# Attention score products in pairs of slots, the transposed product one slot off in its rows, and a pipeline of fewer steps

## The chip, the cores and the metric

The kernel runs on all eight cores of one Trainium2 chip. Each core computes the attention part for all 32 batch elements, since a later normalisation needs statistics over the whole batch, and the feed-forward part for its own four. The metric is the device time in microseconds of the slowest core. Before the change it is 402.56 us in the median of three runs (401.74 to 403.58).

An engine is one of TensorE (PE, matrix products), VectorE (DVE), ScalarE (ACT), GpSimd (POOL) and SyncE (SP, which here only issues transfers). They run side by side and wait for each other through semaphores.

## The reference, cut to what matters

```python
# x: (32, 128, 128); ctx: (32, 120, 128)
qkv = x @ w_qkv.T                                # q, k: 16 heads x 2 maps of width 4
lam = exp(sum(lq1 * lk1)) - exp(sum(lq2 * lk2)) + LAMBDA_INIT
a1, a2 = softmax(q1 @ k1.T * scale) @ v, softmax(q2 @ k2.T * scale) @ v
o  = rms_norm(a1 - lam * a2) * sub_norm_w * (1 - LAMBDA_INIT)
x  = layernorm(x + o @ w_proj.T + b_proj)
x  = layernorm(x + softmax(x @ ctx.T) @ ctx)
x  = layernorm(x + ffn(x))                       # batch statistics, top-8 of keys, gelu
```

## The kernel before, in words

The attention part is a software pipeline written out by hand. `for i in range(STEPS)` runs over 44 steps, and inside a step `for c in range(SLOTS)` over eight slots. Every engine has its own copy of this double loop, with `if c == ...` and `b = i - lag` telling which part of which batch element it does where. So the order of the instructions on each engine is fixed by these numbers alone. Nothing is reordered later, and an instruction that waits holds all that stand behind it on its engine.

One batch element `b` takes this way:

- TensorE projects to q, k, v (L1243). ScalarE and VectorE split q and k into three bf16 parts each (`qk_parts`, `qk_rest`), GpSimd makes the lowest part (L481, L482), and SyncE transposes both by DMA into `q4` and `k4` (L389).
- The 32 maps of scores are computed four at a time: a slot `k` is four score products on 32 rows of the array (L1212), into one of the two banks `s_bank[k % 2]`. VectorE reads the maximum of each row (L802). All maxima of `b` go, split in two (`nm_parts`), through TensorE (nmT, L1252), ScalarE and a DMA into spare rows of `q4`.
- Then the transposed product (L1218) gives the scores with the maximum already subtracted, keys on the partitions, and ScalarE takes the exponential into `p32` (L610). `AT_S`, `AT_MAX`, `AT_ST`, `AT_EXP` say at which slot of the whole run batch 0 begins with each of these. `stream(start, i, c)` gives the batch and slot `k`.
- `weigh` multiplies with v (L1161), ScalarE copies (`pv_s`), `turn_back` transposes (L1173), VectorE divides by the sums (`rs`, `oa`) and takes the difference of the two maps (`od`, L857). GpSimd squares (`osq`), VectorE sums (`oss`), ScalarE and GpSimd make the root (`lnv`, `guess`, `newton`) and GpSimd the normalised `on`.
- Projection (`proj`), residual sum and statistics (`y1`, `st1`, `mv1`), GpSimd's power for the deviation (`rstd1`), `x1`; cross-attention (`s2`, `nmax2`, `p2`, `pv2`), the same again (`y2`, `st2`, `mv2`, `rstd2`, `x2`), its transpose x2T and the statistics `xstats` over channels (L873). In the trace the digits are left out: y, st, mv, rstd, x.

With the last `xstats` the batch statistics are known, and the second part begins: top-8 search, one-hot products, gelu-weighted sums. Its weight preparation is done inside the first part's last steps: `fold_keys` (two groups of 16 products) and `own_products` (eight groups of two), with `gelu` behind them on ScalarE.

Two more things on TensorE. In the first steps it has little to do, and products of zeros (`keep_busy` in `spare`, L1084, and the one at L1207) are put between. And two score-like products on different groups of 32 rows run at the same time: score slot `k` and transposed slot `k - 1` are interleaved one by one.

## Time and profile before

| | |
|---|---|
| median of 3 runs | 402.56 us |
| profiled execution | 404.11 us, its span 401.8 us (slowest core, 7) |
| spans of the eight cores | 393.6 to 401.8 us |
| TensorE, VectorE, ScalarE, GpSimd busy | 82%, 83%, 66%, 51% of the span |
| costliest group | row maxima on VectorE, 256 x 676 ns = 171.7 us |
| next | exponentials on ScalarE, 256 x 615 ns = 148.7 us |

The cores do the same work; their spans differ chiefly by when the first transfers land. A time "at 160.78" is in us from the first instruction of core 7. Durations of neighbours on one engine overlap a little: the next may start about 0.08 us ahead of the end of the one before on VectorE. So the cost of an operation in a full queue is the distance from its start to the next one's start, and the rows are read in that way.

### The profile page before, as it was taken

How to read it: one execution, taken by the hardware profiler on the slowest of the kernel's cores; microseconds unless marked ns; L12 is line 12 of the kernel's file. 1: busy time of each engine (PE TensorE's matmuls, PEld its weight loads, DVE VectorE, ACT ScalarE, POOL GpSimd, SP SyncE). 2: the span in 40 equal slices, each digit the busy share in tenths (PEclk: the TensorE clock that was granted, in tenths of full speed). 3: DMA queues.
4: the chain of work that ended last, by engine and by line, in shares of the span. 5: the costliest groups of instructions: out<-in, count | busy, mean ns of one | idle time of the engine just before them, and what ended most of it. 6: DMA issues, size and time to landing. Idle time of an engine off the chain costs nothing.

```text
span 401.8 us, 13418 instructions; the slowest of 8 cores (393.6 to 401.8 us)
## 1 busy us (share of the span) xinstructions
PE 331.4 (82%) x4815; PEld 207.1 (52%) x4815; DVE 333.8 (83%) x1123; ACT 266.0 (66%) x761; POOL 206.0 (51%) x593
## 2 busy tenths in 40 slices
PE   8699999999999999999999999999988720035664
PEld 3344545556555565555555655565676500034564
DVE  5278878999999999999999999996555599998593
ACT  3425879899988998899889998888622541014220
POOL 1112245566777678767777677867752210652200
PEclk9899989999999999999999999999957875555856
DMA  2984954565679745654564447610000300000000
GB/s 67 195 138 91 130 109 81 119 110 113 96 127 95 124 88 116 123 111 88 108 124 107 93 99 120 69 29 3 2 2 0 105 0 1 0 4 5 2 10 22
DMA packets 91817, 30.38 MB, mean 76 GB/s; under 512 B 76008, under 2 KB 91368, under 8 KB 91624
## 3 DMA queue, kind: packets, MB, share of 16 engines
q1 hardware_dynamic: 91608, 29.45, 39.9%
q8 instruction: 40, 0.66, 0.7%
q14 instruction: 25, 0.20, 0.2%
q10 hardware_dynamic: 144, 0.07, 0.1%
HBM read 11.94 MB, written 0.26 MB: 30 GB/s over the span
## 4 chain that ended last, share of the span: by engine, by line
PE 54%; ACT 14%; DVE 12%; issue 12%; POOL 4%; DMA 2%; SPq 1%; POOLq 0%; DVEq 0%; ACTq 0%
PE psum L1212 14%; PE psum L1161 9%; ACT qk_parts L556 6%; ACT p L610 5%; PE psum L1243 5%; PE psum L1173 4%; PE psum L1218 3%; PE psum L1274 3%; PE psum L1237 2%; PE psum L1084 2%; DVE nmax L802 2%; PE psum L1330 2%; DMA bias_t<-in_L_attn_b_proj 2%; PE psum L1256 2%; DVE top L920 1%
## 5 line engine op out<-in xcount | busy, mean ns | idle before, releaser
L802 DVE TENSOR_REDUCE nmax<-psum 128x4 f32<-128x512 f32 x256 | 171.7, 676 | 10.2 <-PE psum L1212 8.9
L610 ACT ACTIVATE p<-psum 128x512 f32<-128x512 f32 x256 | 148.7, 615 | 16.1 <-PE psum L1218 15.3
L1212 PE MATMUL psum<-k,q 32*128 32x128 bf16 x1024 | 91.2, 215 | 8.5 <-ACT p L610 4.7
L1218 PE MATMUL psum<-q,k 32*128 32x128 bf16 x1024 | 94.3, 217 | 0.6 <-ACT p L610 0.5
L1212 PEld LDWEIGHTS psum<-k,q 32*128 32x128 bf16 x1024 | 55.6, 92 | 71.1 <-issue 34.7
L1161 PE MATMUL psum<-p,vp 128*32 128x256 f32 x1024 | 69.5, 389 | 0.2 <-ACT p L610 0.2
L1218 PEld LDWEIGHTS psum<-q,k 32*128 32x128 bf16 x1024 | 56.4, 93 | 3.6 <-ACT p L610 2.0
L481 POOL TENSOR_TENSOR qk_parts<-qk_rest,qk_parts 128x128 bf16<-128x128 f32 x32 | 14.6, 455 | 68.3 <-ACT qk_parts L556 68.3
L556 ACT ACTIVATE qk_parts<-psum 128x384 bf16<-128x384 f32 x64 | 27.9, 489 | 24.7 <-PE psum L1243 24.5
L1161 PEld LDWEIGHTS psum<-p,vp 128*32 128x32 f32 x1024 | 26.8, 109 | 18.4 <-ACT p L610 0.8
L1243 PE MATMUL psum<-w_qkv,xT_all 128*128 128x384 f32 x64 | 27.9, 518 | 0.0
L556 ACT ACTIVATE qk_parts<-qk_rest 128x256 bf16<-128x256 f32 x64 | 24.4, 461 | 3.8 <-DVE qk_rest L840 3.8
L1330 PE MATMUL psum<-yhi,xhot 64*64 64x16 f16 x384 | 10.6, 194 | 18.8 <-POOL ylo L268 12.5
L1084 PE MATMUL psum<-idle 128*128 128x512 bf16 (+1 forms) x76 | 22.1, 408 | 1.3 <-POOL idle L428 1.3
L873 DVE BATCH_NORM_STATS2 xstats<-psum 128x6 f32<-128x128 f32 x32 | 9.5, 297 | 16.4 <-ACT p2T L556 14.5
L556 ACT ACTIVATE pv_s<-psum 128x512 f32<-128x512 f32 x32 | 20.4, 638 | 2.3 <-PE psum L1161 2.3
L524 POOL TENSOR_TENSOR cand<-top 128x512 f32<-128x512 f32 x2 | 8.9, 4456 | 24.3 <-DVE top L920 24.3
L1173 PE MATMUL psum<-ident_p,pv_s 128*128 128x128 f32 x128 | 21.0, 286 | 0.1
L1330 PEld LDWEIGHTS psum<-yhi,xhot 64*64 64x64 f16 x384 | 9.9, 141 | 19.5 <-issue 19.4
L556 ACT ACTIVATE wsb<-psum 64x512 f32<-64x512 f32 x12 | 7.5, 627 | 17.5 <-PE psum L1330 14.2
L475 POOL TENSOR_TENSOR rstd<-ve,neg_half 128x1 f32<-128x1 f32 x32 | 17.7, 552 | 0.0
L499 POOL TENSOR_TENSOR rstd<-ve,neg_half 128x1 f32<-128x1 f32 x32 | 17.6, 551 | 0.0
(180 smaller groups left out, 738.8 us busy)
## 6 DMA issues: line engine op xcount, KB each, us to landing
xT_all<-in_xT SPq DMA_DIRECT2D x8, 256.0 KB, 3.7
x_all<-in_x SPq DMA_DIRECT2D x8, 256.0 KB, 3.8
cT_all<-in_ctxT SPq DMA_DIRECT2D x8, 240.0 KB, 3.7
c_all<-in_ctx SPq DMA_DIRECT2D x8, 240.0 KB, 3.6
wq_s<-in_L_ffn_w_q SPq DMA_DIRECT2D x16, 64.0 KB, 2.5
iota_t<-const_iota SPq DMA_DIRECT2D x1, 1024.0 KB, 4.8
gel<-in_L_ffn_key_in SPq DMA_DIRECT2D x4, 128.0 KB, 7.0
k<-qk_parts SPq DMA_TRANSPOSE x32, 3.3
```

The source lines that it names most:

```text
L475: nc.gpsimd.tensor_tensor(rstd1[:, :], ve1[:, :], neg_half[:, 0:1], ALU.pow).then_inc(s1["rstd1_ok"], 1)
L499: nc.gpsimd.tensor_tensor(rstd2[:, :], ve2[:, :], neg_half[:, 0:1], ALU.pow).then_inc(s1["rstd2_ok"], 1)
L556: copy = lambda o, i: nc.scalar.activation(o, i, ACT.Copy)
L610: nc.scalar.activation(p32[:, k, :], st_bank[k % 2][:, :], ACT.Exp, scale=SCALE).then_inc(s1["exp_ok"], 1)
L802: nc.vector.tensor_reduce(nmax[b % 2][:, MC * k:MC * k + MC], s_bank[k % 2][:, :].rearrange("q (g k) -> q g k", g=MC), AX.X, ALU.max, nega ...
L1084: mm(bank[1][:, 0:n], idle[:, 0:128], idle[:, 0:n], start=True, stop=True)
L1161: last = mm(pv_bank[VW * g:VW * g + VW, 2 * T * (n // 2):2 * T * (n // 2) + 2 * T], values[:, at:at + VW], p32[:, 2 * n:2 * n + 2, T * g:T ...
L1173: last = nc.tensor.transpose(turned_at(m), pv_s[:, m, :], ident_p[:, :])
L1212: last_s = mm(s_bank[at % 2][:, cols], q4[scored % DEEP][rows, slot, :], k4[scored % DEEP][rows, slot, :], start=True, stop=True)
L1218: last_st = mm(st_bank[k % 2][:, cols], k4[b % DEEP][rows, slot, :], q4[b % DEEP][rows, slot, :], start=True, stop=True)
L1243: mm(qkv_ps, xT_all[b // CHUNK % RING][:, b % CHUNK, :], w_qkv[:, :], start=True, stop=True).then_inc(s1["qkv_ps"], 1)
L1330: last = mm(o, xhot[p][CA * a:CA * a + CA, t // 2, :, t % 2], y[p][CA * a:CA * a + CA, t // 2, :, t % 2], start=(n == 0), stop=(n == 1))
```

## The change

The same operations are done on the same tiles, in another order:

- **Slots in pairs.** Other work of TensorE now stands only behind the odd slots (c = 1, 3, 5, 7). Before, it stood behind c = 0, 2, 4, 5 and 7. `AT_S` and `AT_MAX` become 14, `AT_ST` and `AT_EXP` 30. Score slot `k` and transposed slot `k` then stand in the same slot of the run.
- **Swapped rows.** Since both would use the same 32 rows of the array, the transposed product takes its rows from `turned_slot(k)` (0 and 1 swapped, 2 and 3 swapped, ...), and its exponential goes to `p32[:, turned_slot(k), :]`.
- **Shorter lags.** 41 steps instead of 44: proj at i - 6 (was i - 7), s2 at i - 7 (was 9), pv2 at i - 8 (was 11), x2T and xstats at i - 9 (was 12). `fold_keys` comes at steps B + 2 and B + 3 (was B + 4, B + 5), `own_products` at B + 5 to B + 8, the first `gelu` at B + 6 (was B + 9).
- **VectorE** has rs, oa, od each behind another maximum, and y1, nmax2, st1, y2, oss in one group. **GpSimd** is reordered, with osq between the two parts of the second normalisation. Q is split, made and transposed ahead of K.
- **Banks**: several small results lie in other PSUM banks. xstats no longer waits for p2T, and x2T, proj and turn_back share bank 1.
- **More zero products**: behind each odd slot from 14 to 29 four of them (512, 256, 512, 256 columns) for two slots, five more at slot 19, six more at slot 29, three behind each odd slot up to step 4, and one ahead of each even slot in steps 5 to 8.

```diff
-        LAST1 = 12
-        LATE = B + 6
+        LAST1 = 9
+        LATE = B + 2
...
-        AT_S, AT_MAX, AT_ST, AT_EXP = 18, 19, 35, 36
+        AT_S, AT_MAX, AT_ST, AT_EXP = 14, 14, 30, 30
...
+        def turned_slot(k):
+
+            return k + 1 - 2 * (k % 2)
...
-                            rows, slot = map_rows(k), MC * (k // MC) + s
+                            rows, slot = map_rows(turned_slot(k)), MC * (k // MC) + s
...
+                b = i - 9
+                if live(b):
+
+                    pool.wait_ge(s1["mv2_ok"], b + 1)
+                    nc.gpsimd.tensor_scalar(ve2[:, :], mv2[:, 1:2], EPS, 1.0, ALU.add, ALU.mult).then_inc(s1["ve2_ok"], 1)
+                    nc.gpsimd.tensor_scalar(nmu2[:, :], mv2[:, 0:1], -1.0, 0.0, ALU.mult, ALU.add).then_inc(s1["nmu2_ok"], 1)
+                    pool.wait_ge(s1["ve2_ok"], b + 1)
+                    wait(pool, s1["x2_late"], b - X2_LATE)
+                    nc.gpsimd.tensor_tensor(rstd2[:, :], ve2[:, :], neg_half[:, 0:1], ALU.pow).then_inc(s1["rstd2_ok"], 1)
+                b = i - 5
+                if live(b):
+
+                    pool.wait_ge(s1["od_ok"], b + 1)
+                    wait(pool, s1["oss_ok"], b)
+                    nc.gpsimd.tensor_tensor(osq[:, :, 0:E], od_heads(b), od_heads(b), ALU.mult).then_inc(s1["osq_ok"], 1)
+                b = i - 9
+                if live(b) and b < X2_LATE:
+                    pool.wait_ge(s1["nmu2_ok"], b + 1)
+                    pool.wait_ge(s1["rstd2_ok"], b + 1)
+                    nc.gpsimd.tensor_scalar(x2_of(b), y2[:, :], nmu2[:, :], rstd2[:, :], ALU.add,
+                                            ALU.mult).then_inc(s1["x2_ok"], 1)
...
                         dve.wait_ge(s1["x2T_ps"], b + 1)
-                        wait(dve, s1["p2T_ok"], upto(i - 10))
                         nc.vector.bn_stats(xstats[:, b, :], x2T_ps).then_inc(s1["xst_ok"], 1)
...
                 if i == B + 6:
-                    folded_keys()
-                if i == B + 9:
                     nc.scalar.preload_act_table_set("gelu_and_others")
                     gelu(0)
...
+                at = SLOTS * i + c
...
+                if AT_S <= at < AT_ST and c % 2 == 1:
+                    keep_busy(512, 256, 512, 256)
+                if at == AT_S + 5:
                     keep_busy(512, 512, 512, 512, 512)
+                if at == AT_ST - 1:
+                    keep_busy(512, 512, 512, 512, 512, 512)
+                if AT_ST <= at < 5 * SLOTS and c % 2 == 1:
+                    keep_busy(512, 512, 512)
...
-            FOLD_AT = {B + 4: [0], B + 5: [1]}
+            FOLD_AT = {B + 2: [0], B + 3: [1]}
...
+            WEIGH_AT = {3: (0,), 5: (1,), 7: (2, 3)}
...
+                    b = i - 5
+                    if c == 1 and live(b):
+                        wait(pe, s1["y1_ok"], upto(i - 7))
+                        wait(pe, s1["xst_ok"], upto(i - 10))
+                        wait(pe, s1["x2T_ok"], min(i - 10 + 1, OWN))
+                        turn_back(b)
+                    b = i
+                    if c == 1 and live(b):
+                        if first_of_chunk(b):
+                            pe.wait_ge(xT_in[b // CHUNK % RING], loads_of(b))
+                        wait(pe, s1["rest_ok"], b)
+                        wait(pe, s1["y2_ok"], upto(i - 9))
+                        wait(pe, s1["p2_ok"], upto(i - 8))
+                        mm(qkv_ps, xT_all[b // CHUNK % RING][:, b % CHUNK, :], w_qkv[:, :], start=True, stop=True).then_inc(s1["qkv_ps"], 1)
+                    if live(i - 4):
+                        for n in WEIGH_AT.get(c, ()):
+                            weigh(i - 4, n)
```

TensorE around the projection of a steady step, before. L1212 are score products and L1218 transposed ones, one slot being four of each:

```order
L1218 MATMUL psum<-q,k 128x128
L1212 MATMUL psum<-k,q 128x128
L1218 MATMUL psum<-q,k 128x128
L1237 MATMUL psum<-c_all,p2T 128x128
L1243 MATMUL psum<-w_qkv,xT_all 128x384
L1212 MATMUL psum<-k,q 128x128
L1218 MATMUL psum<-q,k 128x128
```

The same place now, between slot 3 and slot 4 of a batch:

```order
L1218 MATMUL psum<-q,k 128x128
L1212 MATMUL psum<-k,q 128x128
L1218 MATMUL psum<-q,k 128x128
L1229 MATMUL psum<-ident_h,nm_parts 64x128
L1178 MATMUL psum<-ident_p,pv_s 128x128 x4
L1244 MATMUL psum<-w_qkv,xT_all 128x384
L1212 MATMUL psum<-k,q 128x128
L1218 MATMUL psum<-q,k 128x128
```

pv2 has left the projection's side, and nmT and the four transposes of turn_back have come to it.

VectorE around xstats in a steady step, before (L802 is a row maximum, the two st the statistics of y1 and y2, the mv their result):

```order
L802 TENSOR_REDUCE nmax<-psum 128x4
L851 BN_AGGR mv<-st 128x2
L862 TENSOR_REDUCE oss<-osq 128x16
L867 RECIPROCAL rs<-sum 128x1
L802 TENSOR_REDUCE nmax<-psum 128x4
L873 BN_STATS xstats<-psum 128x6
L785 RECIPROCAL rs<-psum 128x32
L802 TENSOR_REDUCE nmax<-psum 128x4
L815 TENSOR_TENSOR y<-psum,x_all 128x128
```

And now (L810 is the row maximum, L884 and L805 are st and mv of y2, L784 is rs of the heads):

```order
L810 TENSOR_REDUCE nmax<-psum 128x4
L875 BN_AGGR mv<-st 128x2
L810 TENSOR_REDUCE nmax<-psum 128x4
L880 BN_STATS xstats<-psum 128x6
L884 BN_STATS st<-y 128x6
L805 BN_AGGR mv<-st 128x2
L810 TENSOR_REDUCE nmax<-psum 128x4 x2
L784 RECIPROCAL rs<-psum 128x32
L810 TENSOR_REDUCE nmax<-psum 128x4
L789 TENSOR_TENSOR oa<-psum,rs 128x256
```

Between xstats and rs there are now st and mv side by side and two maxima. The last two of the listed maxima around rs are those of slots 3 and 4.

GpSimd in a steady step, before:

```order
L449 TENSOR_TENSOR on<-od,orstd 128x128
L458 CAST nm_parts<-nmax 128x4x8
L460 TENSOR_TENSOR nm_parts<-nmax,nm_parts 128x4x8
L466 TENSOR_TENSOR osq<-od 128x16x8
L471 TENSOR_SCALAR ve<-mv 128x1
```

And now (L441 to L445 and L456 are the second normalisation):

```order
L441 TENSOR_SCALAR ve<-mv 128x1
L442 TENSOR_SCALAR nmu<-mv 128x1
L445 TENSOR_TENSOR rstd<-ve,neg_half 128x1
L451 TENSOR_TENSOR osq<-od 128x16x8
L456 TENSOR_SCALAR x_pass<-y,nmu,rstd 128x128
L472 CAST nm_parts<-nmax 128x4x8
L474 TENSOR_TENSOR nm_parts<-nmax,nm_parts 128x4x8
```

osq, which waits for od, has moved to between the deviation and x2 (`x_pass`).

## Rows read from the trace of the kernel before

**Rows 1.** Busy time by stretches, core 7: stretch and its length, then each engine.

```profile
96.50:250.50 154.00, 148.00 (x2142) 89.27 (x2137) 145.80 (x416) 139.67 (x422) 111.18 (x343) 1.00 0.58 107
...
273.50:317.20 43.70, 39.54 (x286) 29.33 (x287) 22.73 (x95) 23.94 (x71) 23.37 (x76) 0.80 0.08 26
```

**Rows 2.** Timeline of VectorE, a steady step: start us, length us, engine, line, operation.

```profile
165.93 0.30 DVE L873 BATCH_NORM_STATS2 xstats<-psum 128x6 f32<-128x128 f32 x1 [0.41 <-ACT p2T L556]
...
166.41 0.63 DVE L802 TENSOR_REDUCE nmax<-psum 128x4 f32<-128x512 f32 x1
...
168.26 0.68 DVE L802 TENSOR_REDUCE nmax<-psum 128x4 f32<-128x512 f32 x1
168.86 0.28 DVE L823 BATCH_NORM_STATS2 st<-y 128x6 f32<-128x128 f32 x1
169.06 0.67 DVE L802 TENSOR_REDUCE nmax<-psum 128x4 f32<-128x512 f32 x1
```

**Rows 3.** Timeline of TensorE, the same steps.

```profile
160.78 0.81 PE L1243 MATMUL psum<-w_qkv,xT_all 128*128 128x384 f32 x2
161.53 0.22 PE L1212 MATMUL psum<-k,q 32*128 32x128 bf16 x1
...
163.31 0.21 PE L1212 MATMUL psum<-k,q 32*128 32x128 bf16 x1 [0.17 <-ACT p L610]
...
163.64 0.24 PE L1252 MATMUL psum<-ident_h,nm_parts 128*64 128x128 bf16 x1
163.81 0.33 PE L1256 MATMUL psum<-ident,on 128*128 128x128 f32 x1
...
165.11 0.66 PE L1173 MATMUL psum<-ident_p,pv_s 128*128 128x128 f32 x4
...
168.92 0.81 PE L1243 MATMUL psum<-w_qkv,xT_all 128*128 128x384 f32 x2
```

**Rows 4.** Timeline of TensorE, the start.

```profile
18.46 0.39 PE L1212 MATMUL psum<-k,q 32*128 32x128 bf16 x4
...
19.96 0.39 PE L1212 MATMUL psum<-k,q 32*128 32x128 bf16 x4
...
20.71 0.39 PE L1212 MATMUL psum<-k,q 32*128 32x128 bf16 x4
...
34.78 0.23 PE L1218 MATMUL psum<-q,k 32*128 32x128 bf16 x1
```

**Rows 5.** Timeline of VectorE, the start and step 10.

```profile
20.39 0.69 DVE L802 TENSOR_REDUCE nmax<-psum 128x4 f32<-128x512 f32 x1 [0.73 <-PE psum L1212]
...
78.25 0.68 DVE L802 TENSOR_REDUCE nmax<-psum 128x4 f32<-128x512 f32 x1
```

**Rows 6.** Groups by line, GpSimd: count, busy us, mean ns of one, idle before.

```profile
L466 POOL TENSOR_TENSOR osq<-od 128x128 f32<-128x128 f32 x32 | 12.8, 399 | 7.1 <-DVE od L857 7.1
...
L503 POOL TENSOR_SCALAR x_pass<-y,nmu,rstd 128x128 f32<-128x128 f32 x21 | 9.4, 447 | 3.8 <-POOL rstd L499 3.8
```

**Rows 7.** Timeline of VectorE, the end of the attention part.

```profile
272.85 0.68 DVE L802 TENSOR_REDUCE nmax<-psum 128x4 f32<-128x512 f32 x1
...
307.60 0.29 DVE L846 BATCH_NORM_STATS2 st<-y 128x6 f32<-128x128 f32 x1
307.93 0.18 DVE L851 BATCH_NORM_AGGREGATE mv<-st 128x2 f32<-128x6 f32 x1
...
316.93 0.30 DVE L873 BATCH_NORM_STATS2 xstats<-psum 128x6 f32<-128x128 f32 x1 [1.87 <-PE psum L1268]
```

**Rows 8.** Timeline of TensorE, the same part: last weighing and first fold.

```profile
287.68 0.64 PE L1161 MATMUL psum<-p,vp 128*32 128x256 f32 x8 [0.17 <-ACT p L610]
...
289.98 1.88 PE L1133 MATMUL psum<-keys_t,wq_s 128*128 128x32 f32 x16
```

**Rows 9.** Timeline of ScalarE, the same part.

```profile
311.16 1.28 ACT L680 ACT_TABLE_LOAD   x1
312.45 1.09 ACT L595 ACTIVATE gel<-psum 128x512 f32<-128x512 f32 x2
```

More of the change, by code:

```diff
@@ L644, in _ @@
                             [T, MAPS, 3, HD])).then_inc(s1["hi_ok"], 1)
+                    if c == 3 and live(b):
                         copy(vp[b % 6][:, :, 0:E], qkv_ps[:, 2 * D:3 * D].rearrange("p (h e) -> p h e", e=E)).then_inc(s1["v_ok"], 1)
-                    if c == 5 and live(i - 5):
-                        weighted_values(i - 5)
-                    if c == 6 and live(b):
+                    if c == 3:
+                        for lag, ps in ((6, "oT_ps"), (7, "x1T_ps"), (8, "p2T_ps")):
+                            if live(i - lag):
+                                act.wait_ge(s1[ps], i - lag + 1)
+                        if live(i - 6):
+                            copy(oT[:, :], oT_ps).then_inc(s1["oT_ok"], 1)
+                        if live(i - 7):
+                            copy(x1T[:, :], x1T_ps).then_inc(s1["x1T_ok"], 1)
+                        if live(i - 8):
+                            wait(act, s1["pv2_ps"], i - 8)
+                            copy(p2T[:, :], p2T_ps).then_inc(s1["p2T_ok"], 1)
+                    b = i
+                    if c == 5 and live(b):
                         act.wait_ge(s1["rest_ok"], b + 1)
@@ new lines, in _ @@
+                    b = i - 7
+                    if c == 7 and live(b):
+                        act.wait_ge(s1["nmax2_ok"], b + 1)
+                        wait(act, s1["y2_ok"], upto(i - 8))
+                        nc.scalar.activation(p2[:, :], s2_ps, ACT.Exp, bias=nmax2[:, :],
+                                             accum_out=sum2[:, :]).then_inc(s1["p2_ok"], 1)
+                    b = i - 9
+                    if c == 7 and 0 <= b < OWN:
+                        act.wait_ge(s1["xst_ok"], b + 1)
+                        copy(x2t_own[:, b, :], x2T_ps).then_inc(s1["x2T_ok"], 1)
@@ L1228, in _ @@
+                    b = i - 7
+                    if c == 5 and live(b):
+                        if first_of_chunk(b):
+                            pe.wait_ge(rows_in[b // CHUNK % RING], rows_of(b))
+                        pe.wait_ge(s1["x1T_ok"], b + 1)
+                        mm(s2_ps, x1T[:, :], cT_all[b // CHUNK % RING][:, b % CHUNK, :], start=True, stop=True).then_inc(s1["s2_ps"], 1)
+                    b = i - 8
+                    if c == 5 and live(b):
                         if first_of_chunk(b):
```

380 lines of the change are left out of this document (160 added, 220 removed).

## The prediction

> **What bounds the kernel now.** I read the table by stretches first, then a steady step on VectorE and TensorE, then the start and the end of the attention part. From 96.5 to 250.5 us the granted clock is full, TensorE is busy 96%, VectorE 95%, ScalarE 91% [rows 1]: no engine has room, so what counts is which waits close the loop of a step. The stretch of 154 us holds 18.9 steps of 8.13 us (the step is that from one row maximum to its like; the projection starts at 160.78 and at 168.92, [rows 3]). VectorE's busy time is 145.80/18.9 = 7.70 us a step, idle 0.43. Nearly all of that idle time is one place, 0.41 us before xstats, which waits for ScalarE's copy p2T [rows 2]. After the last maximum (272.85 + 0.68 = 273.5) come 43.4 us up to the last xstats at 316.93 [rows 7], with the clock at 0.80 on average [rows 1]. In them a few batches go through a long chain of small dependent operations. The rest, 85 us, isn't touched by the change.
>
> **The start, -1.1 us.** The first score product stands at 18.46, the first transposed one at 34.78: 17 slots [rows 4]. What comes ahead of 18.46 (w_in, the transposes of the keys) hangs on the same transfers and copies as now, so I leave it. After: 16 slots. A slot with its two zero products takes 0.75 now (19.96 to 20.71, [rows 4]). In pairs one change between kinds of product goes, about 0.1 us a slot: 16 x 0.65 = 10.4. To it come 11 wide zero products ahead of the first transposed product, at an estimated 0.21 (2.3), two projections at 0.75 (1.5), nmT 0.2, and some 0.8 in which the second slot of a pair waits for a maximum: 15.2, the first transposed product at 33.7. With fewer zero products hidden under maxima it could be 34.8, with more 33.2.
>
> **Steps 4 to 8, about 0.** Each step now gets further zero products: in step 4 three wide ones after each pair, in 5 to 8 one ahead of every pair. TensorE then sets step 4 at 8.2 us. For steps 5 to 8 I go round the loop described below without the operations that don't exist yet: 7.3, 7.8, 7.9, 8.1. That puts score slot 62 (in order of all batches) on VectorE at 77.2; now it starts at 78.25 [rows 5]. So the lead of 1.1 us stays and is neither made larger nor spent. This counts core 7's phase at the lower clock (0.97 on average from 34.8 to 96 in the same table) as gone.
>
> **A steady step.** In the new order slots 3 and 4 of a batch have the largest block between them on TensorE: nmT, four turn_back transposes, the projection. And slot 3 may start only when maximum 1 is read, since both use one bank. So I cut the loop at the end of maximum 1.
> Leg A, to the start of maximum 4: hop to TensorE 0.09 (estimated, half way between 0.05 and 0.14), slot 3 0.33 (163.31 to 163.64), nmT 0.17, turn_back 0.50 (0.66 long less 0.27 for the last one's own length, plus 0.11), projection 0.75 (160.78 to 161.53) [rows 3], then slot 4's first product to VectorE's start 0.43 (19.96 [rows 4] to 20.39 [rows 5]): 2.27. Beside it VectorE does xstats and rs, 0.48 together (165.93 to 166.41), st 0.20, mv 0.09 (estimated from its length in [rows 7] less the 0.08 by which neighbours overlap), two maxima at 0.60 [rows 2]: 1.97. Here a dependent pair becomes adjacent, st then mv. Adjacent they stand 0.33 apart (307.60 to 307.93, [rows 7]), spread ones 0.20 (168.86 to 169.06, [rows 2]): 0.13 more, 2.1 in all. VectorE is ready 0.2 us before slot 4 is. The new wait is there.
> Leg B, maximum 4 to the end of maximum 1: all other VectorE work, 7.70 - 1.97 = 5.73, plus 0.08 by which an end lies behind the next start: 5.81. Small waits for s2 and pv2, which TensorE ends within 0.1 us of their turn: 0.07.
> Sum 8.15 against 8.13. The wait for p2T goes, and the wait for slot 4, the adjacent pair and the ties eat it. Bounds: 7.8 if TensorE never holds VectorE (7.70 + 0.13), 8.5 if every tie falls against it. I take 8.15, because each of its terms has a row. Times 23 steps (9 to 31).
>
> The Trainium skill (VectorE: DVE Perf Modes, The DRAIN you can't avoid) says that a semaphore after every VectorE operation costs nothing beyond the pipe flush, so dependent neighbours would cost no more than spread ones. The 0.33 against 0.20 of [rows 2, 7] disagrees, and the measurement decides. By the rule the lower bound would be 7.7 instead of 7.8, and spreading would earn nothing.
>
> **The last steps, -3.8 us with all above.** After slot 62: 23 x 8.15 + 7.9 (step 32, no projection) + 2.5 = 197.9, so the last maximum starts at 275.1, ends at 275.8: 2.3 later than now, although slot 62 came 1.1 earlier. The reason is that today's steps 10, 11 and 32, 33 are lighter than 8.13 and the new ones reach full load at step 9.
> From there TensorE: two and a half steps of transposed products without scores, 14.9 us (6.1 a step: four pairs at 0.55, weighing 2.1, the small products 1.8), and the first fold inside them, 1.9 (1.88, [rows 8]): the last weighing ends 16.8 after the last maximum. Now it's 288.3 - 273.5 = 14.8 [rows 7, 8]. Then the second fold 1.9, and the last batch's chain. Its some 30 operations, mostly of 0.2 to 0.4 us like those in [rows 7], come to an estimated 15.7 us with hops (turn_back to on 5, to x1 4, to p2 2.5, to x2 and xstats 4). One new obstacle: ScalarE's gelu of the first pair now stands ahead of the last p2T copy: table load 1.28, four gelus at 0.5 (two take 1.09) [rows 9], of which about 3 us are exposed. Together 37.4 behind the last maximum, against 43.4. Today's 28.6 from the last weighing to xstats has three more steps in it, each a round through all engines, with folds and own products on TensorE between. xstats at 313.2: -3.7.
> Profiled execution: 404.1 (span 401.8 and 2.3 around it) - 3.7 = 400.4. The median of the runs is 402.56, 1.55 below the profiled one, so 398.9; I say 399.0.
>
> **Rivals.** (1) VectorE alone sets the step: slot 4 is ready in time. For it: leg A leads by only 0.2. Against: TensorE is itself busy 148.00/18.9 = 7.8 us a step [rows 1]. 7.85 x 23, 6.9 less: 392.
> (2) Slower: the chain at slots 5 to 7. On GpSimd x2 stands behind osq, which waits for od of the same step. Then TensorE's x2T waits for x2, and proj, s2, pv2 and VectorE's y1 wait behind it. od ends 1.87 after maximum 4 starts; hop 0.07, osq 0.40, x2 0.45 [rows 6], hop 0.1: x2T 2.9 to 3.0, y1 0.6 to 0.7 later, at 3.5 to 3.7; its turn on VectorE is 3.45. It decides from 0.05 us on. With 0.25 there and ScalarE's pv_s late for turn_back by 0.05: 8.45, 6.9 more, 406. For it: GpSimd has waits of 0.08 between its dependents; against: it has 1 us of slack a step elsewhere.
> (3) Several of the near ties above (s2, pv2, x1T behind x1 on GpSimd, turn_back behind pv_s) each turn into a wait of 0.05: 8.30, 3.5 more, 402.5. For it: four engines in order, each within 0.1 us of another.
> (4) The end keeps its 28.6 us behind the last weighing, because it's latency and not steps: 16.8 + 28.6 = 45.4 instead of 37.4, 8.0 more, 407. Against: three rounds do go.
>
> **How the numbers follow.** Forecast 0.42, rival 1 0.13, rival 2 0.17, rival 3 0.18, rival 4 0.10. No change is 400.5 to 404.6 (0.5%, what can be told apart). The forecast spreads 396 to 402: 0.36 of it is faster, 0.06 the same. Faster 0.36 + 0.13 + 0.01 = 0.50; same 0.06 + 0.16 + 0.02 = 0.24; slower 0.26. The range takes in both bounds of the step within 8 in 10: 7.85 on one side (392), 8.45 or the long end on the other (407.5).
>
> **What would show it.** The wait before xstats gone; in its place 0.1 to 0.3 us before the maximum behind rs, released by the score products; steady steps of 8.1 to 8.2; the first transposed product at 33.7 on a core that starts like core 7; xstats to its end 37 us behind the last maximum, with p2T behind the gelus. Wrong if the steady step is under 7.95 or over 8.3, if x2T waits for GpSimd in most steps, or if the end is not 4 us shorter.

## The result: 3.8% slower, and the profile after

| | median | runs | profiled execution | slowest span |
|---|---|---|---|---|
| before | 402.15 us | 4 | 404.1 us | 401.8 us (core 7) |
| after | 417.27 us | 4 | 416.19 us | 414.2 us (core 0) |

The ratio is 1.038, with a 95% interval of 1.0345 to 1.0415. I forecast 399.0 us in a range of 391.5 to 408, so the forecast has the wrong sign and the time lies outside the range.

To see where the 15 us are, I cut each core's span at marks that both kernels have: the first score product, score slot 62, the last maximum, the last weighing, the last xstats. Each mark is a start time in the timeline; the table has the median over the eight cores of the profiled execution. The last column is what the prediction's own steps come to on the same marks. (The prediction counts to the end of the last weighing, 0.38 behind the start of its last product in the kernel before; its 17.5 and 20.6 are 17.1 and 21.0 on these marks.)

| stretch (us) | before | after | predicted |
|---|---|---|---|
| start of the span to first score product | 17.5 | 17.6 | as before |
| first score product to first transposed product | 16.3 | 14.9 | 15.2 |
| first score product to slot 62 | 58.3 | 61.4 | 58.7 |
| slot 62 to last maximum | 194.5 | 204.0 | 197.9 |
| last maximum to last weighing | 15.1 | 18.1 | 17.1 |
| last weighing to last xstats | 27.6 | 28.5 | 21.0 |
| last xstats to the end | 83.5 | 82.5 | as before |
| floor of a steady step / mean of steps 12 to 29 | 8.13 / 8.16 | 8.44 / 8.49 | 8.15 |

Against the prediction three stretches are much too long: 2.7 us in the ramp, 6.1 in the steady steps, 7.5 in the last chain. The last weighing is 1.0 late in the median, 0.5 on the cores with the full clock (17.6). The start and the first transposed product came as forecast.

Busy time by stretches of the changed kernel, core 0. Columns as in [rows 1], whose two lines answer to the first and to the second and third here.

```profile
96.50:250.50 154.00, 137.57 (x2037) 80.35 (x2034) 143.71 (x397) 133.93 (x399) 106.20 (x328) 1.00 0.57 105
284.30:303.50 19.20, 17.90 (x200) 10.65 (x196) 8.78 (x36) 12.67 (x35) 9.07 (x28) 0.91 0.01 2
303.50:331.10 27.60, 16.07 (x85) 12.13 (x78) 10.63 (x47) 9.81 (x30) 10.12 (x35) 0.81 0.07 24
```

VectorE is busy 143.71 of 154 us (93%), TensorE 137.57 (89%, from 96%): with the same granted clock of 1.00, both have more idle time than before. So something holds them both. The list of waits on core 0 shows candidates (who waits for whom, us in total, times, longest); for the whole run, the first of them is 19.4 us in 41 waits, and was 8.9 in 11 in the kernel before:

```profile
DVE nmax L810 <- PE psum L1212: 19.4, 41, 2.7
...
DVE nmax L854 <- PE psum L1295: 8.6, 30, 1.1
...
PE psum L1272 <- POOL x_pass L456: 6.6, 21, 0.4
...
PE psum L1212 <- DMA q<-nmT: 2.5, 3, 1.3
```

The wait of xstats for p2T (0.41 a step, [rows 2]) is gone, as forecast. In its place stand a wait of the maximum for score products, one of nmax2 for pv2, and one of x2T for GpSimd. One steady step on VectorE shows where (start, length, operation, idle time before it):

```profile
171.19 0.69 DVE L810 TENSOR_REDUCE nmax<-psum 128x4 f32<-128x512 f32 x1 [0.24 <-PE psum L1212]
...
174.69 0.29 DVE L849 TENSOR_TENSOR y<-psum,x_all 128x128 f32<-128x128 f32 x1
175.21 0.28 DVE L854 TENSOR_REDUCE nmax<-psum 128x1 f32<-128x120 f32 x1 [0.22 <-PE psum L1295]
175.41 0.28 DVE L858 BATCH_NORM_STATS2 st<-y 128x6 f32<-128x128 f32 x1
175.61 0.34 DVE L865 SCALAR_TENSOR_TENSOR y<-psum,rs,x 128x128 f32<-128x128 f32 x1
...
176.75 0.66 DVE L810 TENSOR_REDUCE nmax<-psum 128x4 f32<-128x512 f32 x1
...
177.53 0.28 DVE L884 BATCH_NORM_STATS2 st<-y 128x6 f32<-128x128 f32 x1
177.85 0.18 DVE L805 BATCH_NORM_AGGREGATE mv<-st 128x2 f32<-128x6 f32 x1
```

The same step on TensorE, then GpSimd's osq and x2:

```profile
168.95 0.23 PE L1212 MATMUL psum<-k,q 32*128 32x128 bf16 x1 [0.27 <-DVE nmax L810]
...
169.28 0.24 PE L1229 MATMUL psum<-ident_h,nm_parts 128*64 128x128 bf16 x1
169.55 0.63 PE L1178 MATMUL psum<-ident_p,pv_s 128*128 128x128 f32 x4
170.02 0.81 PE L1244 MATMUL psum<-w_qkv,xT_all 128*128 128x384 f32 x2
170.76 0.23 PE L1212 MATMUL psum<-k,q 32*128 32x128 bf16 x1
...
174.13 0.30 PE L1272 MATMUL psum<-ident,x_pass 128*128 128x128 f32 x1 [0.30 <-POOL x_pass L456]
...
174.71 0.39 PE L1295 MATMUL psum<-c_all,p2T 120*128 120x128 f32 x2
```

```profile
173.15 0.40 POOL L451 TENSOR_TENSOR osq<-od 128x128 f32<-128x128 f32 x1 [0.24 <-DVE od L796]
173.54 0.45 POOL L456 TENSOR_SCALAR x_pass<-y,nmu,rstd 128x128 f32<-128x128 f32 x1
```

Leg A of the prediction runs from the end of maximum 1 to maximum 4. The same maximum 1 of the next step ends at 176.75 + 0.66 = 177.41; one step of 8.52 earlier it ended at 168.89. From there slot 3, nmT, turn_back, projection and slot 4 follow each other without a gap, and maximum 4 starts at 171.19: 2.30, predicted 2.27. Leg B, from 171.19 to 177.41, is 6.22, predicted 5.88. That is where the step is longer, and the rows suggest by what: x2T should start at 173.83 behind the weighing and waits 0.30 for x2, which stands behind osq on GpSimd. y1 starts 3.50 after maximum 4 instead of 3.45, and nmax2 waits another 0.22 until pv2, the last product of TensorE's block, is done.

### The profile page after: what moved, and what is told of

Same layout as the page of the kernel before. It is cut to its first block, busy times and chain, and to the rows that moved or that the text cites. A ratio compares the mean times of both kernels' runs of the same rounds, so it can differ in the third digit from the quotient of the medians.

```text
span 414.2 us, 13469 instructions; the slowest of 8 cores (412.1 to 414.2 us)
## 1 busy us (share of the span) xinstructions
PE 319.2 (77%) x4827; PEld 194.1 (47%) x4835; DVE 337.3 (81%) x1124; ACT 268.3 (65%) x761; POOL 206.0 (50%) x592
## 4 chain that ended last, share of the span: by engine, by line
POOL 25%; DVE 21%; PE 21%; issue 17%; ACT 7%; DMA 4%; SPq 3%; POOLq 0%; DVEq 0%; ACTq 0%
DVE nmax L810 3%; PE psum L1212 3%; ACT p L611 3%; POOL rstd L445 3%; POOL rstd L507 3%; DMA q<-nmT 3%; PE psum L1166 3%; DVE topi L929 3%; POOL on L497 2%; POOL x L511 2%; PE psum L1084 2%; SPq L390 2%; POOL x_pass L456 2%; PE psum L1272 2%; DMA k<-qk_parts 2%
## 5 line engine op out<-in xcount | busy, mean ns | idle before, releaser
L810 DVE TENSOR_REDUCE nmax<-psum 128x4 f32<-128x512 f32 x256 | 167.5, 678 | 19.7 <-PE psum L1212 19.4
L611 ACT ACTIVATE p<-psum 128x512 f32<-128x512 f32 x256 | 144.5, 618 | 25.5 <-PE psum L1218 25.2
L1212 PE MATMUL psum<-k,q 32*128 32x128 bf16 x1024 | 87.1, 216 | 16.2 <-DVE nmax L810 9.7
L1218 PE MATMUL psum<-q,k 32*128 32x128 bf16 x1024 | 86.9, 217 | 0.5 <-ACT p L611 0.2
L1212 PEld LDWEIGHTS psum<-k,q 32*128 32x128 bf16 x1024 | 56.3, 92 | 65.9 <-DVE nmax L810 48.3
L1166 PE MATMUL psum<-p,vp 128*32 128x256 f32 x1024 | 76.0, 392 | 0.0
L1218 PEld LDWEIGHTS psum<-q,k 32*128 32x128 bf16 x1024 | 55.5, 93 | 2.7 <-ACT p L611 1.9
L557 ACT ACTIVATE qk_parts<-psum 128x384 bf16<-128x384 f32 x64 | 27.9, 489 | 19.6 <-PE psum L1244 16.3
L481 POOL TENSOR_TENSOR qk_parts<-qk_rest,qk_parts 128x128 bf16<-128x128 f32 x64 | 28.0, 458 | 13.7 <-ACT qk_parts L557 13.7
L1244 PE MATMUL psum<-w_qkv,xT_all 128*128 128x384 f32 x64 | 26.3, 492 | 0.0
L488 POOL TENSOR_TENSOR newton<-oss,guess 128x16 f32<-128x16 f32 x32 | 7.1, 222 | 37.9 <-ACT guess L657 37.9
L472 POOL CAST nm_parts<-nmax 128x32 bf16<-128x32 f32 x32 | 6.8, 212 | 36.8 <-DVE nmax L810 36.8
L1178 PE MATMUL psum<-ident_p,pv_s 128*128 128x128 f32 x128 | 20.6, 284 | 1.3 <-issue 0.5
L451 POOL TENSOR_TENSOR osq<-od 128x128 f32<-128x128 f32 x32 | 12.9, 404 | 17.1 <-DVE od L796 17.1
L445 POOL TENSOR_TENSOR rstd<-ve,neg_half 128x1 f32<-128x1 f32 x32 | 17.7, 554 | 0.0
```

The lines of the kernel that those rows point to most:

```text
L445: nc.gpsimd.tensor_tensor(rstd2[:, :], ve2[:, :], neg_half[:, 0:1], ALU.pow).then_inc(s1["rstd2_ok"], 1)
L481: nc.gpsimd.tensor_tensor(v[:, n, :, at, :], qk_rest[b % 2][:, n, :, :], v[:, n, :, MID_AT, :], ALU.subtract).then_inc(s1["lo_ok"], 1)
L557: copy = lambda o, i: nc.scalar.activation(o, i, ACT.Copy)
L611: nc.scalar.activation(p32[:, turned_slot(k), :], st_bank[k % 2][:, :], ACT.Exp, scale=SCALE).then_inc(s1["exp_ok"], 1)
L810: nc.vector.tensor_reduce(nmax[b % 2][:, MC * k:MC * k + MC], s_bank[k % 2][:, :].rearrange("q (g k) -> q g k", g=MC), AX.X, ALU.max, nega ...
L1166: last = mm(pv_bank[VW * g:VW * g + VW, 2 * T * (n // 2):2 * T * (n // 2) + 2 * T], values[:, at:at + VW], p32[:, 2 * n:2 * n + 2, T * g:T ...
```

## Experiments

All edits are made to the changed kernel unless the text says otherwise. The stretches quoted are medians over the eight cores, on the marks of the table above. Ratios are against runs of the kernel before on the same chip.

**x2_first.** x2 ahead of osq on GpSimd.

```diff
                 b = i - 5
-                if live(b): ... osq ...
                 b = i - 9
                 if live(b) and b < X2_LATE: ... x2 ...
+                b = i - 5
+                if live(b): ... osq ...
```

> The changed kernel with one edit: on GpSimd x2 of batch i-9 stands ahead of osq of batch i-5 instead of behind it; nothing else moves. Theory (the chain at slots 5 to 7): in the steady steps x2T waits 0.30 for x2, behind it proj, s2 and pv2 are late, and VectorE loses 0.13 ahead of y1 and 0.22 ahead of nmax2. With the edit x2T no longer waits, both losses go, the step falls from 8.45 to 8.15; 24 steps of 0.3: 7 us less, about 410. Rival (the block of nmT, turn_back and projection between score slots 3 and 4 is what holds VectorE): the same 0.35 reappears as a longer idle time ahead of maximum 4 (0.24 becomes 0.5 to 0.6), the step stays at 8.4 and the time at 416 to 417. Second rival (near ties cost wherever they are): half of it, step 8.30, 413.5.

Measured: 415.21 us, 1.0298 (1.0227 to 1.037). This interval overlaps that of the changed kernel, so the total alone shows little; the stretches do. The floor of the steps fell from 8.44 to 8.10, their mean only to 8.30, the figure of the second rival, and slot 62 to the last maximum from 204.0 to 198.9. In a step at the floor (core 3) no wait is shown at y1 and nmax2 any more, and what is left is the forecast wait of leg A, 0.17:

```profile
224.20 0.65 DVE L810 TENSOR_REDUCE nmax<-psum 128x4 f32<-128x512 f32 x1
...
227.07 0.69 DVE L810 TENSOR_REDUCE nmax<-psum 128x4 f32<-128x512 f32 x1 [0.17 <-PE psum L1212]
...
230.46 0.28 DVE L849 TENSOR_TENSOR y<-psum,x_all 128x128 f32<-128x128 f32 x1
230.77 0.28 DVE L854 TENSOR_REDUCE nmax<-psum 128x1 f32<-128x120 f32 x1
...
232.32 0.66 DVE L810 TENSOR_REDUCE nmax<-psum 128x4 f32<-128x512 f32 x1
```

The theory holds for a step at the floor. Leg A is here 227.07 - 224.85 = 2.22 and leg B 232.98 - 227.07 = 5.91, the 5.88 of the prediction. y1 starts 3.39 after maximum 4 where it was 3.50, and nmax2 0.31 after y1 where it was 0.52: these 0.32 are nearly all by which leg B was too long, and x2's place was their price. The first rival is out, since the wait ahead of maximum 4 did not grow.

But 0.15 of the 0.34 is missing in the mean step. Core 3's list of waits shows one that is longer than before the edit (it was 5 waits of 2.5 us in all on this core, now 9 of 5.3):

```profile
PE psum L1212 <- DMA q<-nmT: 5.3, 9, 1.0
```

And of the 5.1 us that the steps gained, 1.7 are lost again between the last maximum and the last weighing, 19.8 instead of 18.1. The granted clock falls there on seven cores instead of four, and the slowest core, 4, takes 23.1.

**pv2_first.** On TensorE behind slot 5: s2 and pv2 ahead of x2T and proj.

> The changed kernel with one edit on TensorE behind slot 5: s2 and pv2 are issued ahead of x2T and proj instead of behind them. Theory (x2T's wait for GpSimd is charged twice on VectorE): s2 and pv2 now end before x2 is ready, so nmax2's 0.22 of waiting goes; x2T starts without a wait but 0.15 later than now, and proj and y1 with it. Net 0.1 a step: 8.35, about 2.5 us less, 414.7. If nmax2's wait is no part of the loop: 417, within 1. If y1 is what decides: 0.15 a step more, 420.5.

Measured: 419.15 us, 1.0423 (1.0341 to 1.0505): not told apart from the changed kernel by its time. The stretch of the steady steps is: 201.5 instead of 204.0, floor 8.28, mean 8.38. nmax2's waits went from 30 of 8.6 us to one of 0.7, while y1 now waits 0.19 in a step. So nmax2's wait was part of the loop, worth 0.1 to 0.17 a step, and the expectation of 8.35 is about right. The 2.5 us are not in the total; behind the last maximum 0.6 us more were spent, and single steps of the profiled execution are longer, up to 9.3.

**sp_order.** SyncE's queue shows a late transfer of nmT. After, then before (SPq: issue on SyncE's queue):

```profile
167.19 1.25 SPq L390 DMA_TRANSPOSE q<-qk_parts  x1
...
170.50 1.48 SPq L345 DMA_DIRECT2D c_all<-in_ctx  x1
172.03 0.62 SPq L397 DMA_DIRECT2D q<-nmT  x1
```

```profile
165.37 0.63 SPq L396 DMA_DIRECT2D q<-nmT  x1
```

nmT's copy ends at 170.41 in the first and at 165.34 in the second. Before, the queue was waiting for it; now two transposes, a w_q load and a piece (of ctx, `c_all`) stand in front of it.

```diff
             for i in range(STEPS):
                 ... nmT(i - 3) ...
+                if i > 0: later_loads(i - 1); the pieces of i - 1
                 ... transposes of q and k (i) ...
-                later_loads(i); the pieces of i
```

> The changed kernel with one edit on SyncE's queue: the transfer of nmT is issued ahead of the loads of that step (w_q and the pieces of x, xT, ctx, ctxT) instead of behind them. In the trace of the changed kernel nmT is copied at 170.41 and its transfer issued at 172.03, because two transposes, a w_q load and a piece stand in front of it; in the kernel before it was issued 0.03 behind its copy. Theory (nmT's transfer lands late for the transposed products of slot 6 in some steps, and these are the steps above the floor of 8.45): the steps of 8.5 to 9.2 outside steps 9 to 12 fall to 8.45, the sum over all steps is 1 to 2 us less, about 415.7. Rival (these steps are longer because of something else, the load on the DMA engines itself): within 0.5 of 417.3.

Measured: 418.89 us, 1.0429 (1.038 to 1.0477); floor 8.44, mean 8.48. The time and the median stretch (203.9) are as without the edit, so the gain that was forecast fell out. The mechanism is half there: the waits for nmT's transfer are gone (3 of 2.5 us on core 0), and with them the single steps of 8.8 to 9.4 that three cores had; the steps of 8.53 stayed. With the loop of 8.44 the late transfer is covered in all but a few steps.

**x2_sp_nmt** and **x2_sp.** x2_sp is x2_first and sp_order together. x2_sp_nmt also moves nmT's product into TensorE's wait behind slot 7:

```diff
-                    b = i - 3
-                    if c == 1 and live(b): ... nmT product ...
+                    b = i - 2
+                    if c == 7 and live(b): ... nmT product ...
```

> The changed kernel with three edits: x2 ahead of osq on GpSimd, nmT's transfer ahead of the loads on SyncE, and on TensorE the product nmT of batch i-2 behind slot 7 instead of batch i-3 behind slot 1. Theory (with x2 in time, the block between slots 3 and 4 is what VectorE waits for, 0.17 us in each step at the floor of 8.11, and nmT is 0.14 to 0.17 of that block; behind slot 7 it lies in TensorE's wait for maximum 0): the floor falls to 7.95 to 8.0, the steps of 8.3 to 8.5 in the middle of the trace with x2 alone go, the last maximum starts 5 to 6 us earlier than in that run; time 409 to 410. Rival (another loop of nearly the same length, through the transposed products' exponentials and pv_s, holds the step): the floor stays at 8.1, and only the middle steps get shorter: 412.5. Against both: the last part of 46 to 50 us behind the last maximum could grow by what the steps save.

> The changed kernel with two edits: x2 ahead of osq on GpSimd, nmT's transfer ahead of the loads on SyncE (nmT's product stays behind slot 1). With x2 alone the floor of the steps was 8.10 and their mean (steps 12 to 29) 8.30; with these two and nmT's product moved it was 8.05 and 8.07. SyncE's edit without x2 changed nothing (8.44 and 8.48, as in the changed kernel). Theory (once x2 is in time, the step is short enough that nmT's transfer, issued up to 2.1 us late, comes late for slot 6): the waits of TensorE for that transfer go (9 waits, 5.3 us on core 3 with x2 alone), mean step 8.12, time 410 to 411. Rival (the middle steps of 8.3 to 8.5 went because nmT's product moved): mean step 8.3, time as with x2 alone, 415.

Measured: with all three edits 408.84 us, 1.0183 (1.013 to 1.0235), floor 8.05, mean 8.07, slot 62 to the last maximum 195.0. Without the nmT move 411.68 us, 1.0242 (1.0173 to 1.0311), floor 8.10, mean 8.13. On core 3 the waits for nmT's transfer are gone. So SyncE's order is worth 0.17 a step once x2 is in time (8.30 to 8.13), and next to nothing before that. The nmT move brings 0.06 more in the mean step; the totals with and without it overlap. The wait ahead of maximum 4 is indeed gone, but nmax2 now waits, on core 3:

```profile
166.81 0.69 DVE L812 TENSOR_REDUCE nmax<-psum 128x4 f32<-128x512 f32 x1
...
170.19 0.28 DVE L851 TENSOR_TENSOR y<-psum,x_all 128x128 f32<-128x128 f32 x1
170.62 0.28 DVE L856 TENSOR_REDUCE nmax<-psum 128x1 f32<-128x120 f32 x1
```

Maximum 4 at 166.81 has no wait ahead of it any more; from y1 to nmax2 it is 0.43 (0.40 in most steps), where x2_first has 0.31 at its floor and pv2_first 0.21. The floor was forecast at 7.95 to 8.0, and this new wait of about 0.1 is what it misses by.

**before_xst.** An edit to the kernel before: xstats and rs behind the maximum of slot 0 instead of ahead of it.

```diff
-                    if c == 0 and live(i - 6): head_sums(i - 6)
                     ... maximum of slot c ...
+                    b = i - 13
+                    if c == 0 and live(b) and b < B - 1: ... xstats ...
+                    if c == 0 and live(i - 6): head_sums(i - 6)
                     ...
-                    b = i - 12
-                    if c == 7 and live(b): ... xstats ...
```

> The kernel before with one edit on VectorE: xstats of batch i-13 and rs stand behind the maximum of slot 0 instead of xstats of batch i-12 ahead of rs and that maximum (the last batch keeps its old place). Theory (VectorE's idle time of 0.41 a step is only the wait for p2T's copy, with work that is ready behind it): the maximum takes the idle time, the step falls from 8.13 to 7.85 or so, 22 steps: 5 to 6 us less, about 397. Rival (TensorE, busy 7.8 us a step, or the loop through its blocks is as tight): the idle time moves to the next maximum, the step stays within 0.05 and the time within 1 us of 402.5. This tells whether the wait that the change takes away in its own way was worth anything.

Measured: 399.55 us, 0.9948 (0.9917 to 0.9978), 0.5% faster and the fastest of all kernels here. The step is 7.94 to 7.95 in the mean on all cores, 0.19 shorter, and slot 62 to the last maximum 190.4 instead of 194.5. VectorE no longer waits ahead of xstats in these steps; its rows of before are in [rows 2], and these are now core 3's:

```profile
161.99 1.28 DVE L800 TENSOR_REDUCE nmax<-psum 128x4 f32<-128x512 f32 x2
163.19 0.29 DVE L807 BATCH_NORM_STATS2 xstats<-psum 128x6 f32<-128x128 f32 x1
163.39 0.34 DVE L785 RECIPROCAL rs<-psum 128x32 f32<-128x32 f32 x1
```

So the wait that the change takes away was real, and one edit of order won 0.19 of its 0.41, where 0.28 was forecast. y1 now waits about 0.08 and the maximum behind oa 0.07. Of the 4.1 us of the steps only about 2 are in the total, where 5 to 6 were forecast; where the others went is open.

**late_folds** and **late_gelu.** The two terms of the end that I had priced. late_folds puts both folds two steps later, with the copy of the folded keys and the first own products one step later. late_gelu puts the table load and the first gelus one step later (`i == B + 7`), and all own products of the second pair behind the last step. The edit of late_folds, cut to the folds:

```diff
-            FOLD_AT = {B + 2: [0], B + 3: [1]}
+            FOLD_AT = {B + 4: [0], B + 5: [1]}
```

> The changed kernel with the two folds of the keys (16 products, 1.9 us) after steps 36 and 37 instead of 34 and 35, the copy of the folded keys one step and the first own products one step later. Theory (the first fold stands in front of the last transposed products, the second between the last weighing and its turn_back): the last weighing comes 1.9 sooner and turn_back of the last batch 0.6 sooner again, and the folds then lie in TensorE's idle time of 3 us a round: 2.5 us less, 414.7. Rival (in the last steps a round of 7.5 us goes through ScalarE, GpSimd and VectorE in a fixed order, and TensorE is not in it): the last weighing comes sooner but the rounds take it back, 416.5.

> The changed kernel with the table load and the four gelus of the first pair on ScalarE one step later, so behind the copy p2T of the last batch, and the second pair's own products on TensorE all after the last step. Theory: p2T's copy of the last batch starts 2.6 us sooner (324.7 instead of 327.25 counted on core 0), and pv2, y2, x2 and the last xstats follow: 2.5 us less, 414.7. Rival (the gelus then stand in front of the copies of the score products behind xstats, and what was won is lost there): within 0.5 us of 417.

Measured: late_folds 418.84 us, 1.0387 (1.0322 to 1.0453). On cores whose clock stays at 1.0 the last weighing comes 17.0 to 17.1 behind the last maximum instead of 17.6, so 0.5 and not 1.9 sooner, and the stretch behind it grew by 0.5. The rival holds in this: what came sooner is taken back behind it. TensorE's idle time in the stretch went from 1.27 to 1.95 us, so part of the fold had only filled idle time.

late_gelu 420.23 us, 1.0417 (1.0352 to 1.0483). From the last weighing to the last xstats it is 26.3 instead of 28.5, close to the 2.5 forecast, and from there to the end 85.2 instead of 82.5. ScalarE in the changed kernel (core 0), then with the edit (core 2):

```profile
324.03 1.28 ACT L679 ACT_TABLE_LOAD   x1
...
327.25 0.31 ACT L557 ACTIVATE p2T<-psum 120x128 f32<-120x128 f32 x1
```

```profile
324.18 0.28 ACT L557 ACTIVATE p2T<-psum 120x128 f32<-120x128 f32 x1 [0.68 <-PE psum L1262]
...
330.68 0.60 ACT L596 ACTIVATE gel<-psum 128x512 f32<-128x512 f32 x1 [2.84 <-PE psum L1147]
```

The copy p2T follows p2 directly now (21.3 behind the last weighing, 23.8 without the edit), but the gelus of the second pair start only at 330.68, since their products also moved; the end pays for it. So of the 3 us that I counted for the gelus 2.2 are really there, and can't be had by this move.

**tail_pool.** The kernel x2_sp_nmt, with GpSimd's order changed from step 33 on:

```diff
+                if i - 6 < X1_LATE: newton ... on (i - 5), then ve1, nmu1, rstd1 (i - 6)
+                else: ve1, nmu1, rstd1 (i - 6), then newton ... on (i - 5)
```

It tests what sets a round in the last steps. One such round of the changed kernel, core 0, from y1 to y1: VectorE, ScalarE (guess), GpSimd, VectorE, TensorE, VectorE.

```profile
309.92 0.29 DVE L849 TENSOR_TENSOR y<-psum,x_all 128x128 f32<-128x128 f32 x1 [0.99 <-PE psum L1277]
310.85 0.28 DVE L854 TENSOR_REDUCE nmax<-psum 128x1 f32<-128x120 f32 x1 [0.63 <-PE psum L1295]
...
312.07 0.22 ACT L657 ACTIVATE guess<-lnv 128x16 f32<-128x16 f32 x1
...
312.36 0.22 POOL L488 TENSOR_TENSOR newton<-oss,guess 128x16 f32<-128x16 f32 x1 [3.24 <-ACT guess L657]
...
315.53 0.55 POOL L445 TENSOR_TENSOR rstd<-ve,neg_half 128x1 f32<-128x1 f32 x1
...
316.11 0.35 DVE L829 TENSOR_SCALAR x_pass<-y,mv,rstd 128x128 f32<-128x128 f32 x1 [0.71 <-POOL rstd L445]
...
316.85 0.64 PE L1277 MATMUL psum<-w_pt,oT 128*128 128x128 f32 x2
...
317.52 0.29 DVE L849 TENSOR_TENSOR y<-psum,x_all 128x128 f32<-128x128 f32 x1 [0.99 <-PE psum L1277]
```

Nothing but small operations, each behind the one before: 7.6 us, of which 3.72 are GpSimd's (312.36 to 316.08). In these steps a batch gets one stage further in each such round.

> The kernel with x2 first, nmT's transfer ahead and nmT's product behind slot 7 (408.84 us), and one more edit: on GpSimd, from step 33 on, the group ve1, nmu1, rstd1 of batch i-6 stands ahead of newton to on of batch i-5. Theory (in the last steps a round is 7.5 us because GpSimd's 3.7 us stand in line behind guess, with ScalarE, VectorE and TensorE in the same chain): rstd1 is worked out while GpSimd waits for guess anyway, the chain gets 0.5 shorter a round in four rounds: from the last weighing to the last xstats 25.7 instead of 27.65, time 407. Rival (these rounds are held by something else, TensorE at the lower clock): 27.6 stays, and the time is within 0.5 of 408.8.

Measured: 406.23 us, 1.0108 (1.0064 to 1.0152). From the last weighing to the last xstats 26.4 instead of 27.65, and to the last weighing 17.0 instead of 17.5 at full clock. The theory holds: these stretches are 1.8 shorter, with 2 forecast. The total is 2.6 less, but its interval overlaps that of x2_sp_nmt, and the clock fell ahead of the last weighing on three cores here and on seven there.

**warm_tail.** Also on x2_sp_nmt, zero products behind odd slots of steps 34 to 36.

> The kernel with x2 first, nmT's transfer ahead and nmT's product behind slot 7 (408.84 us), with two zero products of 512 columns behind each odd slot of steps 34 to 36 on TensorE, into a bank that the maxima no longer use (24 products, 5.2 us at full clock). In the runs so far the stretch from the last maximum to the last weighing is 17.5 to 17.6 us on cores whose granted clock stays at 1.0 in it and 19 to 23 us on cores where it falls to 0.5 before its end; in the kernel before it is 15.1 on all cores. Theory (TensorE idles too much in these steps and the clock falls): the clock stays at 1.0 up to the last weighing on all cores, and the stretch is 17.5 to 18.5 on all of them instead of a median of 19.2; time 407.5. Rival (the products only stand in the way, most of them in the path): the stretch is 19 to 20 on all cores, and the time is 409 to 410.

Measured: 406.68 us, 1.0147 (1.0088 to 1.0206). From the last maximum to the last weighing: x2_sp_nmt on core 0 and on core 1, then warm_tail on core 1.

```profile
273.80:291.20 17.40, 16.28 (x196) 10.24 (x196) 8.62 (x36) 12.60 (x35) 9.18 (x29) 1.00 0.02 2
```

```profile
273.80:296.80 23.00, 22.11 (x200) 12.84 (x196) 9.33 (x39) 12.86 (x36) 9.13 (x29) 0.70 0.01 1
```

```profile
271.70:291.10 19.40, 18.71 (x212) 11.24 (x210) 9.16 (x38) 12.92 (x35) 9.22 (x29) 1.00 0.01 2
```

With the mean granted clock at 1.00 the stretch takes 17.4, at 0.70 it takes 23.0. With the zero products it is 19.1 to 19.4 on all eight cores and the clock 1.00 on all. Both theories are half right: the clock stays up, and the products cost 1.9 in the path. A kernel's time is that of its slowest core, so a certain 19.4 beats a draw between 17.5 and 23.0; but the interval of this run and that of x2_sp_nmt overlap, so a gain in total is not shown.

**no_zeros** and **five_edits.** No zero products ahead of the even slots of steps 5 to 8; alone, and together with the four edits of tail_pool.

> The changed kernel without the zero products ahead of the even slots of steps 5 to 8 (8 of 512 columns, 8 of 256); all others stay. Theory (they stand in TensorE's way while it sets the pace): TensorE has 2.5 us less to do, score slot 62 comes 1.5 us sooner after the first score product (59.7 instead of 61.2), and the time is 1.5 less, 415.8. Rival (they lie in idle time and keep the granted clock up): slot 62 no sooner, and on some cores a stretch of granted clock 0.5 between 40 and 85 us, 2 to 3 us more on these, 418 to 420.

> The changed kernel with five edits together: x2 ahead of osq, nmT's transfer ahead of the loads, nmT's product behind slot 7, rstd1 ahead of newton from step 33 on, and no zero products ahead of the even slots of steps 5 to 8. Theory (the stages add up): slot 62 comes 59.1 to 59.5 us after the first score product (60.6 less 1.2 to 1.5, as without these zero products in the changed kernel), the steps stay at 8.04 to 8.06, and the last stages at 17.0 and 26.4; 406.2 less 1.3: 405.0, 0.7% above the kernel before. What is left then is the ramp (1 us), one more us up to the last weighing at full clock, and cores on which the clock falls before it. Rival (the time saved in the ramp is lost again at the end, as without the zero products in the changed kernel, where the last weighing came 19.2 instead of 18.1 behind the last maximum): 406 to 407.

Measured: alone 419.76 us, 1.0457 (1.0404 to 1.051); slot 62 comes 59.9 after the first score product instead of 61.4, as the theory says, but the total shows none of it: the last weighing comes 19.2 behind the last maximum instead of 18.1, with the clock below 1.00 there on all eight cores instead of four. All five together: 404.68 us in 12 runs, 1.0054 (1.0025 to 1.0082). On four cores slot 62 comes at 59.4, the forecast time, on the other four at 61.9 to 62.8. The stretch from 50 to 64 us on core 0 and on core 2:

```profile
50.00:64.00 14.00, 13.38 (x211) 7.24 (x209) 13.18 (x33) 13.09 (x38) 6.54 (x22) 1.00 0.52 107
```

```profile
50.00:64.00 14.00, 13.37 (x161) 7.44 (x161) 10.38 (x24) 10.78 (x28) 6.29 (x20) 0.76 0.37 74
```

Core 2 has the lower of the two clock levels in part of it (mean 0.76). TensorE is busy in 13.37 of 14.00 us, as on core 0, and does 161 products where core 0 does 211. So here the rival has its share: without these zero products TensorE is quicker through the ramp or, on some cores, falls to half clock and is slower. Alone they could be left out on all eight cores without that. Why it comes only with the shorter steps of five_edits is open. Even so mended the new layout is no faster than the kernel before: slot 62 to the last maximum takes 194.8 (194.5 before), the stretch ahead of it 2.4 more and the one up to the last weighing 2.7 more, and the last chain 1.2 less.

## Why the prediction was wrong

**The start** held: 14.9 to the first transposed product, predicted 15.2.

**Steps 4 to 8** missed by 2.7. I let TensorE set step 4 and went round the loop for the rest with the zero products hidden. no_zeros shows that those ahead of the even slots cost 1.5 of it. The other 1.2 were not tested.

**Steady step, leg A** held: 2.30 for 2.27, and the wait that I forecast ahead of maximum 4 stands there, 0.17 to 0.24. It is what stays in x2_first's floor when the rest is gone.

**Steady step, leg B** is the step that failed. I allowed 0.07 for "small waits for s2 and pv2". Over the 5.81 for VectorE itself, leg B's 6.22 leaves 0.41. Of this 0.32 is the price of x2 behind osq on GpSimd: against x2_first, where x2 is in time and leg B 5.91, y1 came 0.11 later and nmax2 another 0.21. I had this mechanism on the page, as rival 2: x2T 2.9 to 3.0 after maximum 4 (measured: 174.13 - 171.19 = 2.94). I gave it 0.17, though its own sum put y1 0.05 to 0.25 behind its turn and said that it decides from 0.05 on. That its 8.45 a step is the measured 8.44 to 8.45 is partly luck: it put 0.25 at y1 and 0.05 at turn_back, which starts 0.03 behind the end of nmT. What I left out is that nmax2 waits for pv2, the last product of the block, because both use one bank. Two more things are not in the prediction. Steps 9 to 12, the only ones in which ScalarE also copies x2T, take 8.64 on all cores (8.30 once x2 is in time); that the copy is the reason was not tested. And nmT's transfer is issued late, because the new order of SyncE's queue puts other issues ahead of it; it costs single steps in this kernel, and 0.17 a step in one with a shorter loop.

VectorE's own work is not part of the miss. Its busy time went from 7.70 a step ([rows 1]) to 143.71/18.2 = 7.9, but that is not work alone: an operation with idle time behind it counts at its full length, one in a full queue at 0.08 less. That leg B of x2_first is within 0.03 of the prediction says that the 5.81 put in for VectorE were right. So were the 0.13 for the adjacent pair in leg A: st then mv are 0.32 apart at 177.53 and 177.85, while st and the independent y2 are 0.20 apart (175.41, 175.61). The Trainium skill (VectorE: DVE Perf Modes, The DRAIN you can't avoid) says that a semaphore after each operation costs nothing extra. The prediction took its 0.33 against 0.20 as speaking against that, but they do not: st raises a semaphore in both cases. The 0.12 come where the next operation waits for its neighbour's result. Rival 1's 7.85 was not reached by any edit, since one wait for TensorE always stayed: 0.17 ahead of maximum 4, or 0.1 at nmax2 in x2_sp_nmt (8.05).

**The last steps** failed in one term. The last weighing came at 17.6 at full clock, predicted 17.1 on the same marks. The chain behind it, which I estimated at 15.7 plus fold and gelus (20.6, or 21.0 on the marks), took 27.6 to 28.7: rival 4's price, to which I gave 0.10. The four parts on core 0: turn_back to on 8.4 (estimated 5), to x1 6.7 (4), to p2 3.2 (2.5), to xstats 7.2 (4 and 3 for the gelus). I added up the operations of one batch's chain. But each engine works its list in order, so a stage waits until GpSimd has also done the other two batches' norms, and a stage costs a round. tail_pool shows GpSimd's part in this: one group moved, and the stretch is 1.25 shorter. That the rest of the chain is of the same kind is read from the rows of one round, not tested. There are fewer rounds than before, but longer ones: the last y2 operations stand 7.9, 7.6, 4.3 and 5.1 apart on core 0, in the kernel before 6.9, 3.1, 4.9, 3.0 and 2.5 (core 7). Last, the granted clock, for which the prediction had no term: in the kernel before it stays at 1.0 up to the last weighing on all eight cores; in the changed one it doesn't on four, where the stretch takes 18.6 to 19.1.

So the sign was wrong because two rivals on the slower side came true together, 6.1 and 7.5 us over the forecast, where I had priced them at 6.9 and 8.0 and weighed them too low. The ramp added 2.7 and the last weighing 1.0. The range left out such a sum.

## What to carry to other kernels

When a step is at the limit of several engines, follow each in-order queue through one whole step of the new order, DMA issues too, and ask of every bank who writes last in it: in this kernel a reader waits for that one, not for its own product. A wait that your own sum puts behind its turn is a term of the forecast and no rival. And at the end of a pipeline count rounds of the slowest chain through all engines, not the operations of one batch. One move of the waiting instruction behind ready work (before_xst) made the kernel 0.5% faster, which the new layout with five mends did not.
